# Count products at the front of an attention group, with addresses packed in one word

**Profile.** The page is one execution under the profiler, slowest core; times in us unless marked ns, Lnnn a source line. Parts: engine busy times, 40 slices in busy tenths (PEclk is TensorE's granted clock), DMA queues, the critical chain, the costliest instruction groups (busy, mean ns, idle before and its releaser), DMA issues. The chain is left out here.

```text
span 4240.4 us, 67164 instructions
## 1 busy us (share of the span) xinstructions
PE 3411.3 (80%) x16589; PEld 2310.6 (54%) x16590; DVE 2310.1 (54%) x7564; ACT 1519.7 (36%) x3233; POOL 1486.1 (35%) x1499
## 2 busy tenths in 40 slices
PE   2757888888888888867999998997877777777778
PEld 1445666666566666654555555564536555555544
DVE  6566777777777777775222222223425445554558
ACT  3133444444444444424131313121644333433422
POOL 3042333333333333300646463620002445554510
PEclk9867777777777777787999999998998888888889
DMA  2267766666776656823545353531782233333320
GB/s 78 70 224 224 141 145 147 139 141 150 142 149 146 140 141 146 146 69 89 174 134 171 127 183 117 187 107 48 192 206 82 86 91 93 96 94 88 96 56 22
DMA packets 492932, 537.96 MB, mean 127 GB/s; under 512 B 233309, under 2 KB 409131, under 8 KB 492489
## 3 DMA queue, kind: packets, MB, share of 16 engines
q1 hardware_dynamic: 399001, 281.52, 27.9%
q0 software_dynamic: 82592, 237.73, 20.4%
q10 hardware_dynamic: 11280, 18.02, 1.2%
HBM read 414.48 MB, written 102.16 MB: 122 GB/s over the span
## 5 line engine op out<-in xcount | busy, mean ns | idle before, releaser
L1090 POOL DMA_INDIRECT rows<-att_dram,idx x512 | 561.4, 1096 | 1006.8 <-PE p_out L1153 873.8
L1153 PE MATMUL p_out<-rows,hot 128*128 128x266 f32 x2048 | 768.3, 526 | 153.3 <-DVE rows L1287 96.4
L1153 PEld LDWEIGHTS p_out<-rows,hot 128*128 128x128 f32 x2048 | 495.6, 260 | 265.6 <-DVE rows L1287 104.4
L1635 PE MATMUL p_lo<-cbuf,parts 128*128 128x400 f16 x1750 | 585.4, 334 | 6.2 <-issue 6.2
L1636 PE MATMUL p_hi<-cbuf,parts 128*128 128x400 f16 x1750 | 585.2, 334 | 2.6 <-issue 2.2
L2218 POOL DMA_INDIRECT col_rows<-col_dram,m_idx x440 | 417.6, 949 | 463.5 <-ACT m_idx L2298 327.5
L1706 POOL DMA_INDIRECT rec_dram<-records,edge_place x416 | 411.4, 989 | 429.4 <-PE p_hi L1739 199.8
L1663 DVE TENSOR_TENSOR node_sum<-p_hi,low_sb 128x400 f32<-128x400 f32 x80 | 45.9, 574 | 560.9 <-ACT low_sb L1654 499.9
L1287 DVE TENSOR_TENSOR rows<-rows 128x512 f32<-128x512 f32 x512 | 348.0, 680 | 0.2 <-ACT rows L1056 0.2
L1056 ACT ACTIVATE rows<-zz 128x64 f32<-128x64 f32 x128 | 40.8, 319 | 789.6 <-DVE zz L1315 789.6
L2373 DVE TENSOR_TENSOR agg_sum<-agg_sum,p_sum 128x256 f32 x440 | 185.1, 421 | 221.1 <-remote 81.5
(11 more groups left out here) (455 smaller groups left out, 6387.2 us busy)
## 6 DMA issues: line engine op xcount, KB each, us to landing
cbuf<-count_dram SPq DMA_DIRECT2D x40, 2500.0 KB
count_dram<-x_sb SPq DMA_DIRECT2D x32, 1500.0 KB
dl_rep<-dl_dram SPq DMA_DIRECT2D x128, 256.0 KB
g_rows<-count_dram SPq DMA_DIRECT2D x25, 800.0 KB, 4.6
rec_dram<-blank ACTq DMA_DIRECT2D x1, 17600.0 KB, 72.7
m_group_rows<-rec_dram SPq DMA_DIRECT2D x110, 160.0 KB
records<-in_edges POOLq DMA_DIRECT2D x32, 520.0 KB
pen<-pen_dram SPq DMA_DIRECT2D x512, 8.0 KB
```

The costliest lines, as they stand in the source:

```text
L1090: nc.gpsimd.indirect_dma_start(rows[r][:, u, :], None, att_dram, bass.IndirectOffsetOnAxis(ap=idx[r][:, u:u + 1].bitcast(U32), axis=0)).th ...
L1153: m = nc.tensor.matmul(p_out[:, side, 0:HALF], hot[k][:, u, :], rows[k][:, u, side * HALF:(side + 1) * HALF], start=(u == 0), stop=(u == U ...
L1635: nc.tensor.matmul(p_lo[m][:], parts[:, k, m, 1, :], cbuf[q][:, k, :], start=(k == 0), stop=(k == NT - 1))
```

**Timings so far.**

| | us |
|---|---|
| median of 3 runs | 4253.31 (4252.9 to 4255.46) |
| the profiled execution, its own time | 4242.24 |
| its span, first to last instruction | 4240.4 |
| TensorE matmul busy | 3411.3 (80%) |
| VectorE busy | 2310.1 (54%) |
| ScalarE busy | 1519.7 (36%) |
| GpSimd busy | 1486.1 (35%) |

**Task.**

```python
def gat_conv(x, src, dst, W, a_src, a_dst, bias, heads, out_ch, n):
    h = (x @ W).reshape(n, heads, out_ch)
    e = leaky_relu((h * a_src).sum(-1)[src] + (h * a_dst).sum(-1)[dst], 0.2)
    m = segment_max(e, dst, n)
    ex = exp(e - m[dst])
    a = ex / (segment_sum(ex, dst, n)[dst] + 1e-16)
    return segment_sum(h[src] * a[:, :, None], dst, n).reshape(n, -1) + bias

for l in range(5):      # second layer
    msg = norm[:, None] * (h[row] + edge_fea)
    agg = segment_sum(msg, col, n)
    ...
```

**Change tried.** TensorE's group now begins with two products that nobody reads (`keep_clock`), the turning back of the running maxima, clearing and carry, then node maxima and all six counts; the transposition stands behind the first message sum, and more of the unread products stand between the message sums. The six addresses of a group are packed in one word: the low 9 bits hold the carry's column, three bits each hold the place of steps 1 to 5. ScalarE empties the counts at the end of the same group, not in the next. VectorE scales the accumulator without waiting for the message sums, and waits before it adds them. Ahead of the loop, the second normalisation and the last two of six table products change places with other work. Cut:

```diff
+CARRY, AT_BITS = 512, 3
@@ set-up of the count table
+                    n = by_step_products(key_row, minus)
+                    n = by_step_products(lo_row, None)
...
+                    n = by_step_products(None, ones)
@@ VectorE and ScalarE of the set-up
+                    dve.wait_ge(h0_ready, NT)
+                    norms.append(norm_vector(dve, "n1", h0))
                     k = Order(dve, key_order)
...
-                    dve.wait_ge(h0_ready, NT)
-                    norms.append(norm_vector(dve, "n1", h0))
...
+                    norm_root(act, *norms[1])
                     for n in range(6):
...
-                    norm_root(act, *norms[1])
@@ GpSimd makes the table
-                    o.did(TS(step_table[:, :, 1:], at_f[:], float(AT), None, ALU.mult))
+                    o.did(TT(at_f[:], at_f[:], shift_f[:], ALU.mult))
...
+                    o.link(TT(word_f[:, 1, :], word_f[:, 1, :], word_f[:, 0, :], ALU.add))
+                    o.did(nc.gpsimd.tensor_copy(step_word[:], word_f[:, 1, :]))
@@ ScalarE, attention
-                            if not is_first(j):
-                                evacuate(j - 1, j, i if k == 1 else None)
...
                                 rescale(j + 1, (k + 1) % 2)
+                            evacuate(j, j + 1, i if k == 0 else None)
@@ TensorE, attention
                         def clear(j):
-                            pe.wait_ge(empty_ready, 1 if is_first(j) else 2)
+                            if isinstance(j, int) and j == 1:
+                                pe.wait_ge(empty_ready, 2)
...
                         def work(j, k, tiles):
                             q = k % 2
+                            keep_clock(2)
                             if within(j, 1):
                                 turn_back(j + 1)
-                                node_tops(j + 1, (k + 1) % 4)
-                            table = step_table[:].rearrange("o b i -> o (b i)")
-                            at = (*read_registers(nc, table, j * CS, 1, ET.PE, HALVES - WD),
-                                  *read_registers(nc, table, j * CS + 1, CS - 1, ET.PE, (CS - 1) * AT))
-                            add_up(j, k, 0)
-                            add_up(j, k, 1)
+                            (word,) = read_registers(nc, step_word, j, 1, ET.PE, 2 ** 24 - 1)
                             clear(j)
                             if not is_first(j):
-                                carry(at[0])
+                                carry(nc.s_assert_within(word & (CARRY - 1), 0, HALVES - WD, ...))
+                            if within(j, 1):
+                                node_tops(j + 1, (k + 1) % 4)
                             pe.wait_ge(hots_ready, j + 1)
-                            for v in range(CS // 2):
-                                count(q, v, at[v])
-                            add_up(j, k, 2)
-                            for v in range(CS // 2, CS):
-                                m = count(q, v, at[v])
+                            for v in range(CS):
+                                m = count(q, v, at_word(word, v))
                             m.then_inc(counted, 1)
+                            keep_clock(2)
+                            add_up(j, k, 0)
                             if within(j, 2):
                                 turn(j + 2)
+                            keep_clock(2)
+                            add_up(j, k, 1)
+                            keep_clock(2)
+                            add_up(j, k, 2)
                             if within(j, 1):
                                 look_up(j + 1, tiles[k])
                             add_up(j, k, U - 1)
+
+                        def at_word(word, v):
+                            if v == 0:
+                                return 0
+                            return nc.s_assert_within((word >> (1 + AT_BITS * (v - 1))) & (7 * AT), 0, v * AT, ...)
+
+                        def keep_clock(n):
+                            for i in range(n):
+                                nc.tensor.matmul(idle[:], ident16[:], nothing[:, 0:240], start=True, stop=True, skip_group_check=True)
@@ VectorE, attention
                         def scale_sums(j, q, tile):
-                            dve.wait_ge(sums_ready, j + 1)
...
-                        def add_sums(tile):
+                        def add_sums(j, tile):
+                            dve.wait_ge(sums_ready, j + 1)
```

More of the change, by code:

```diff
@@ L212, in program @@
         window = sb("window", [1, CT], F32, early)
-        step_table = sb("step_table", [1, GROUPS, CS], I32, early)
+        step_word = sb("step_word", [1, GROUPS], I32, early)
         take_table = sb("take_table", [1, ROUNDS, 4], I32, early)
@@ L471, in _, with by_step_products @@
                     nc.tensor.matmul(sums[0:NT, 32:33], per_part[:], ones[:, 0:1], start=True, stop=True).then_inc(count_sums, 1)
-                    n, half = 0, CT // 2
-                    pe.wait_ge(sel_ready, 1)
-                    for rows, step_scale in ((key_row, minus), (lo_row, None), (None, ones)):
+                    half, n = CT // 2, 0
+                    def by_step_products(rows, step_scale):
+                        parts = 1 if rows is None else P
                         for v in range(2):
[L476 to L479, removed]
+                            if n + v >= 4:
+                                pe.wait_ge(key_taken, n + v - 3)
+                            target = turned[(n + v) % 4][0:parts, 0:half]
                             for b in range(KB):
@@ L484, in _ @@
                             if step_scale is not None:
-                                t = nc.tensor.matmul(target, step_scale[0:1, 0:len(parts)], step_no[0:1, v * half:(v + 1) * half],
+                                t = nc.tensor.matmul(target, step_scale[0:1, 0:parts], step_no[0:1, v * half:(v + 1) * half],
                                                      start=False, stop=True)
                             t.then_inc(turned_ready, 1)
-                            n += 1
+                        return n + 2
+                    pe.wait_ge(sel_ready, 1)
+                    n = by_step_products(key_row, minus)
+                    n = by_step_products(lo_row, None)
                     pe.wait_ge(steps_ready, 1)
@@ L746, in program @@
             at_f = sb("at_f", [1, GROUPS, CS - 1], F32, ctx)
+            shift_f = sb("shift_f", [1, GROUPS, CS - 1], F32, ctx)
+            word_f = sb("word_f", [1, 2, GROUPS], F32, ctx)
             ahead_f = sb("ahead_f", [1, GROUPS - 1], F32, ctx)
@@ L800, in _ @@
                     o.did(nc.gpsimd.memset(side_f[:], 0.0))
-                    o.did(nc.gpsimd.memset(step_table[:, 0:1, 0:1], WIDE))
+                    o.did(nc.gpsimd.memset(word_f[:, 0, 0:1], WIDE))
+                    for v in range(CS - 1):
+                        o.did(nc.gpsimd.memset(shift_f[:, :, v:v + 1], float(CARRY << v * AT_BITS)))
                     o.did(TT(at_f[:], by_step[:, :, 1:], by_step[:, :, 0:1].broadcast_to([1, GROUPS, CS - 1]), ALU.subtract))
@@ L815, in _ @@
                     o.link(TT(ahead_f[:], ahead_f[:], same_f[:], ALU.mult))
-                    o.did(TS(step_table[:, 1:, 0], ahead_f[:], float(WIDE), None, ALU.add))
+                    o.did(TS(word_f[:, 0, 1:], ahead_f[:], float(WIDE), None, ALU.add))
+                    o.link(TT(word_f[:, 1, :], at_f[:, :, 0], at_f[:, :, 1], ALU.add))
+                    for v in range(2, CS - 1):
+                        o.link(TT(word_f[:, 1, :], word_f[:, 1, :], at_f[:, :, v], ALU.add))
+                    o.link(TT(word_f[:, 1, :], word_f[:, 1, :], word_f[:, 0, :], ALU.add))
+                    o.did(nc.gpsimd.tensor_copy(step_word[:], word_f[:, 1, :]))
                     o.did(TS(store_table[:, :, 0], firsts[:, :, 0], float(WD), None, ALU.mult))
@@ L946, in program @@
                 counts = ps("counts", [P, CS * AT], F32, inner)
+                idle = ps("idle", [P, 240], F32, inner)
                 p_step = ps("p_step", [P, 512], F32, inner)
@@ L1084, in _ @@
                         rounds(act, work)
-                        evacuate(GROUPS - 1, GROUPS, None)
                     @block.gpsimd
@@ L1175, in work @@
                             q = k % 2
+                            keep_clock(2)
                             if within(j, 1):
                                 turn_back(j + 1)
-                                node_tops(j + 1, (k + 1) % 4)
-                            table = step_table[:].rearrange("o b i -> o (b i)")
-                            at = (*read_registers(nc, table, j * CS, 1, ET.PE, HALVES - WD),
-                                  *read_registers(nc, table, j * CS + 1, CS - 1, ET.PE, (CS - 1) * AT))
-                            add_up(j, k, 0)
-                            add_up(j, k, 1)
+                            (word,) = read_registers(nc, step_word, j, 1, ET.PE, 2 ** 24 - 1)
                             clear(j)
```

(31 more changed lines are left out.)

**Predicted.** The prediction took VectorE and TensorE taking turns in the attention loop as the bound: 12.3 us a group falls to 10.1, 2.2 us less, 128 times, 280 us in all. It forecast 3,975 us, range 3,915 to 4,085.

**After the run.** The kernel now needs 4.5% less time.

| | before | after |
|---|---|---|
| median, us | 4255.38 (10 runs) | 4066.47 (9 runs, 4043.08 to 4089.69) |
| ratio, 95% interval | 1 | 0.955 (0.953 to 0.958) |
| profiled execution, its time / span, us | 4242.24 / 4240.4 | 4049.54 / 4047.8 |
| first to last message sum, us | 248.3 to 1828.5: 1580 | 251.9 to 1619.8: 1368 |
| one group, us (128 in the loop) | 12.3 | 10.7 |

The change makes the kernel 4.5% faster, about 189 us. The loop alone became 212 us shorter. About 20 us of that do not show in the time. I take the difference for spread between executions; no run tests that by itself.

A forecast was written before the change was run, and what follows sets the result against it.

The forecast's parts named there:

- the transposition stands last, and the 2.3 us in front of VectorE's scan go when it moves: Attention loop: transposition behind clearing, carry and six count products; moved behind the first message sum, the 2.3 us mostly go.
- the counts wait for one-hots that VectorE makes last: TensorE's order in the attention loop: clearing, carry and count products, ahead of the transposition, wait for VectorE's last-made one-hots.
- the message sums return to the higher clock: TensorE in the attention loop: sixteen message products at 0.27 us instead of 6.0 us a group save 1.7 us.
- the three terms that the prediction summed for TensorE: TensorE, per group: message products save 1.7 us, clearing about 0.6 us, eight added products cost 1.2 us.
- a floor of 9.2 to 9.6 us: Attention group without VectorE's waits: 9.2 us, or 9.6 us if the register loads at the loop's head stay.
- 10.1 us in practice because two full engines wait on each other: Attention group: VectorE waits some tenths for node maxima, now behind clearing and carry; 10.1 us, 2.2 us less.
- the emptying of PSUM at the end of ScalarE's group stays off this path: End of ScalarE's group in the attention loop: emptying PSUM there was taken not to lengthen the path; no size given.
- The strongest other way: Clock stays low, added products and later node maxima lengthen TensorE's round by 1 us: 4,380 us; chance of slower 0.05.

**Why the prediction was right in direction and range, and what it missed.**

The prediction was 3,975 us, between 3,915 and 4,085; measured were 4066 us. It expected 280 us from the loop; the loop gave 212, the time 189.

**The main cause.** VectorE and TensorE pass work back and forth once a group, and TensorE's round was too long: a group took 12.3 us, and VectorE waited 3.1 of them. The change shortens that round: groups that no store disturbs now take 8.6 to 9.9 us. No single part makes the gain. The largest part that was tried alone is the packed word, which the prediction did not price. The kernel before with that word alone took 4115 us (ratio 0.966). Between the node maxima and the first message sum its TensorE queue reads one word, 0.30 us, instead of six in two reads, 0.31 and 1.24 us, and TensorE's idle time in front of message sums fell from 1.1 to 0.14 us a group. The whole change without the word, with six words read at the front, took 4102 us; with the word but the counts back in their old place it took 4106 us. Each of these three kernels has about three quarters or more of the gain; all together give 4066 us.

The parts do not add up, and the store of the counts, once every four groups, is one reason that the traces show. With the word alone no group is long behind a store. With the counts back in their old place the group behind a store takes 15 to 18 us as a rule. With six words at the front ScalarE no longer waits for gathered rows (14 us instead of 162 in 500 to 1,500 us), while TensorE waits 1.3 us a group where its register reads stand. So in these kernels the store takes back part of what the parts gain. What each part is worth with that store spread over several groups, no run shows.

**Step: the transposition stands last, and the 2.3 us in front of VectorE's scan go when it moves.** The wait went (2.3 to 0.2 us a group), but the move alone does not end it. With the transposition alone moved forward the kernel took 4219 us, 1% less, and VectorE waited 2.9 us a group for the look-up instead. Moving the thing that the wait named let the next one in TensorE's round take its place. The prediction should have asked how long the whole of TensorE's round is.

**Step: the counts wait for one-hots that VectorE makes last.** Wrong. The counts of a group use one-hots made in the group before. In 500 to 1,500 us of the kernel before, TensorE's loads for the counts waited 2.1 us in all for them. What stood ahead of the counts made TensorE late for them: the register reads, and message sums at a low clock.

**Step: the message sums return to the higher clock.** Right. The mean granted clock between 500 and 1,500 us went from 0.78 to 0.92, and the sums from 6.0 to 4.8 us a group; 1.7 us less were predicted, 1.2 came. But the unread products were not needed for it: without them the clock was 0.91 and the time 4077 us, with an interval that overlaps that of 4066. In the old order they do raise the clock, to 0.85, and bring 1.7%. They cost 1.6 us a group rather than the 1.2 predicted, and the clearing gained 0.4 us rather than 0.6. So the three terms that the prediction summed for TensorE give nothing (1.2 and 0.4 saved, 1.6 spent) instead of 1.1 us. One reading behind them was mixed: 0.27 us is busy time per product, while 526, 540 and 299 ns are mean lengths of single records, which overlap. By busy time those products took 0.38, 0.41 and 0.19 us each in the kernel before.

**Step: a floor of 9.2 to 9.6 us, and 10.1 us in practice because two full engines wait on each other.** The floor was right and is reached: three groups in four take 8.6 to 9.9 us. The last part of the sum failed. VectorE's wait for the node maxima, given as the reason for 10.1 us, is not among the waits of the changed kernel between 500 and 1,500 us. The mean is 10.7 us because every fourth group, as a rule, takes 13 to 17. That the emptying of PSUM at the end of ScalarE's group stays off this path was right: with the emptying left there and the store of the counts cut in three parts, a group takes 9.3 us.

**The missing term.** Once every four groups 1,500 KB of counts are stored in runs of 480 bytes. In both kernels no packet of a row gather started for 9 to 12 us after nearly every such store, though gathers were issued 1 to 6 us after it. In the kernel before, rows gathered from 1,062.4 us on were wanted at about 1,076.7 us, and ScalarE waited 0.8 us for them. In the changed kernel, rows gathered from 988.9 us on were wanted at 997.9 us and came at 1,004.1. With the store cut in three parts, in three successive groups, the changed kernel took 3882 us (0.911), 184 us less; the kernel before with the same cut took 4232 us (0.993). With the store cut in both, the change makes the loop 351 us shorter (1,543 to 1,192), 2.7 us a group, more than the 2.2 predicted; the uncut store takes back 1.4 us of a group in the changed kernel (10.7 against 9.3). The measured time lay in the range by some luck: two errors, too small a gain and no burst, partly cancelled. Why most of these stores drain at half the rate of the few quick ones stays open.

**The strongest other way**, TensorE's clock staying low with longer rounds, did not come: the clock rose.

**What to carry to other kernels.**

Read the engine's queue as well as the engine: register reads, which no busy time shows, can stand in the middle of the chain; packing six values in one word shortened the chain here, and moving the six reads to the front of the round did not hide them. When a loop gets shorter, look for work that comes once in several rounds and lasts about as long as the slack of a prefetch; the shorter round uncovers it, and cutting it into parts can be worth as much as the change itself. Before moving the one thing that a wait names, ask how long the whole round is; here the wait only moved to the next thing.

**What the runs showed of the hardware.**

A read of one word into a register of TensorE's queue took 0.30 us (median of 128). Of the two reads of the old table the one of one word has a median of 0.31 us and the one of five 1.24 us, so each further word cost about 0.23 us, an estimate from these medians. The Trainium skill, page "Runtime: NRT & Kernel Launch", section "Instruction fetch mechanics", gives about 200 ns per register for `TENSOR_LOAD`, there for registers loaded from HBM; here the words lie in SBUF, and the 0.23 us are close to that. With six words read at the front of the group, 28 of 29 reads of five words that began within 4 us of a store of counts took 3.3 to 4.7 us. In the kernel before such reads began 6 to 7 us after a store and took 1.2 to 1.5 us.

A store of 3,200 runs of 480 bytes on SyncE's queue held up gathers issued by GpSimd. Where no store was near, a gather's first packet came 1.6 us after its issue. In the stall shown, gathers issued 3.3 to 7.8 us after the store had their first packet 10.7 us after it, and while they were due the store's packets went from 27 ns to about 100 ns each. The Trainium skill, page "DMA: Bandwidth & Descriptors", section "Queues, rings and completion order", says that each DMA engine goes round the queue rows that have work and drains a whole packet, typically 9 to 17 and at most 64 descriptors, from one before it switches. By that rule the gathers should have moved between the store's packets, if their descriptors were queued by then. Here 1,255 runs of the store started between 1.6 us after the first gather's issue and its first packet; that is an estimate of 78 per engine if they lie evenly on the 16. Whether the gathers' descriptors were queued by then the trace does not show, so it leaves open whether the rule held. What held the gathers was not isolated; that cutting the store helps was shown.
